# Attention output product with operands cut into high and low halves instead of plain float32

## The diff under test

`pT` becomes `pT_hi` and `pT_lo`, and `v_t` becomes `v_hi` and `v_lo`. ScalarE's copies out of PSUM now write the rounded high halves. VectorE gets eight new subtractions for `pT_lo` (128 x 768 each) and four for `v_lo` (128 x 512 each), with their places in its list. `attend` is now six rounded products: four with `pT_hi`, then a wait for `pT_lo`, then two with it. The scores stay plain float32.

```diff
-        pT = sb("pT", [P, 3 * 2 * P])
+        pT_hi, pT_lo = cut_pair("pT", [P, 3 * 2 * P])
-        v_t = sb("v_t", [P, KT, NG * D])
+        v_hi, v_lo = cut_pair("v", [P, KT, NG * D])
...
# TensorE: values, turn_probs, project
-                    pe.wait_ge(v_done, n)
+                    pe.wait_ge(v_lo_done, n)
...
-                    pe.wait_ge(pT_done, g)
+                    pe.wait_ge(pT_lo_done, g)
...
             def attend(g):
-                pe.wait_ge(pT_done, g + 1)
+                pe.wait_ge(pT_hi_done, g + 1)
                 if g:
                     pe.wait_ge(o_lo_done, g)
                 if g % 4 == 0:
-                    pe.wait_ge(v_done, 2 * (g // 4) + 2)
+                    pe.wait_ge(v_lo_done, 2 * (g // 4) + 2)
                 at = slice(g * D, (g + 1) * D)
-                nc.tensor.matmul(psO[:], v_t[:, 0, at], pT[:, 0:4 * P], start=True, stop=False)
-                nc.tensor.matmul(psO[:, 2 * P:4 * P], v_t[:, 1, at], pT[:, 4 * P:6 * P], start=False,
-                                 stop=True).then_inc(o_mm, 1)
+                tiles = ((psO[:], slice(0, 4 * P)), (psO[:, 2 * P:4 * P], slice(4 * P, 6 * P)))
+                for t, (dst, cols) in enumerate(tiles):
+                    nc.tensor.matmul(dst, v_hi[:, t, at], pT_hi[:, cols], start=t == 0, stop=False)
+                    nc.tensor.matmul(dst, v_lo[:, t, at], pT_hi[:, cols], start=False, stop=False)
+                pe.wait_ge(pT_lo_done, g + 1)
+                for t, (dst, cols) in enumerate(tiles):
+                    mm = nc.tensor.matmul(dst, v_hi[:, t, at], pT_lo[:, cols], start=False, stop=t == 1)
+                mm.then_inc(o_mm, 1)
...
# VectorE
+            def v_low(n):
+                at = slice(n // 2 * QUARTER, (n // 2 + 1) * QUARTER)
+                low(v_hi_done, n + 1, v_lo[:, n % 2, at], bank_v[n], v_hi[:, n % 2, at], v_lo_done)
+            def pT_low(g):
+                low(pT_hi_done, g + 1, pT_lo[:], psT[:].rearrange("p a b -> p (a b)")[:, 0:6 * P], pT_hi[:], pT_lo_done)
...
             normalise_probs(0)
+            v_low(0)
             cut(1)
+            v_low(1)
             cut(1)
             for i in range(NG):
                 todo = pieces_to(TO_CUT[i]) - n_cut[0]
+                pT_low(i)
                 if i + 1 < NG:
                     row_max(i + 1)
                 cut(min(2, todo))
                 if i + 1 < NG:
                     normalise_probs(i + 1)
                 o_low(i)
+                if i < 2:
+                    v_low(i + 2)
                 cut(todo - min(2, todo))
...
# ScalarE
-                high(v_mm, n + 1, v_t[:, n % 2, n // 2 * QUARTER:(n // 2 + 1) * QUARTER], bank_v[n], v_done)
+                high(v_mm, n + 1, v_hi[:, n % 2, n // 2 * QUARTER:(n // 2 + 1) * QUARTER], bank_v[n], v_hi_done)
-                high(pT_mm, g + 1, pT[:], psT[:].rearrange("p a b -> p (a b)")[:, 0:6 * P], pT_done)
+                high(pT_mm, g + 1, pT_hi[:], psT[:].rearrange("p a b -> p (a b)")[:, 0:6 * P], pT_hi_done)
```

More of the change, by code:

```diff
@@ L209, in build_program @@
         k_mm, k_done = sem("k_mm"), sem("k_done")
-        v_mm, v_done = sem("v_mm"), sem("v_done")
+        v_mm, v_hi_done, v_lo_done = sem("v_mm"), sem("v_hi_done"), sem("v_lo_done")
         q_mm, q_sb_done, qT_mm = sem("q_mm"), sem("q_sb_done"), sem("qT_mm")
@@ L214, in build_program @@
         exp_done, rinv_done, prob_done = sem("exp_done"), sem("rinv_done"), sem("prob_done")
-        pT_mm, pT_done = sem("pT_mm"), sem("pT_done")
+        pT_mm, pT_hi_done, pT_lo_done = sem("pT_mm"), sem("pT_hi_done"), sem("pT_lo_done")
         o_mm, o_hi_done, o_lo_done = sem("o_mm"), sem("o_hi_done"), sem("o_lo_done")
@@ L466, in project @@
                 if g == 0:
-                    pe.wait_ge(v_done, 4)
+                    pe.wait_ge(v_lo_done, 4)
                 mm = three_each(psW[:], [(o_hi[g % 3][:, h, :], o_lo[g % 3][:, h, :],
@@ L834, in late_k_out, with v_high @@
                 copy(k_t[:, g:g + 2, :], two).then_inc(k_done, 2)
-            def v_out(n):
-                high(v_mm, n + 1, v_t[:, n % 2, n // 2 * QUARTER:(n // 2 + 1) * QUARTER], bank_v[n], v_done)
+            def v_high(n):
+                high(v_mm, n + 1, v_hi[:, n % 2, n // 2 * QUARTER:(n // 2 + 1) * QUARTER], bank_v[n], v_hi_done)
             def q_out(g):
@@ L857, in exponentials, with pT_high @@
                                          accum_out=rsum[:, i:i + 1]).then_inc(exp_done, 1)
-            def pT_out(g):
-                high(pT_mm, g + 1, pT[:], psT[:].rearrange("p a b -> p (a b)")[:, 0:6 * P], pT_done)
+            def pT_high(g):
+                high(pT_mm, g + 1, pT_hi[:], psT[:].rearrange("p a b -> p (a b)")[:, 0:6 * P], pT_hi_done)
             def o_high(g):
@@ L885, in _ @@
             k_out(2)
-            v_out(0)
+            v_high(0)
             k_out(3)
             cut(1)
-            v_out(1)
+            v_high(1)
             q_turn_out(1)
@@ L895, in _ @@
                 todo = pieces_to(TO_CUT[i]) - n_cut[0]
-                pT_out(i)
+                pT_high(i)
                 if i < 2:
@@ L905, in _ @@
                 if i < 2:
-                    v_out(i + 2)
+                    v_high(i + 2)
                 cut(todo - min(2, todo))
```

## The program it belongs to

```python
# x: (4, 256, 512); 32 query heads and 8 key/value heads of width 128, latent width 32 a head
h = layernorm(x)
q = (h @ Wq.T) per head                       # 32 heads
kc, vc = h @ Wk_down.T, h @ Wv_down.T         # latents
k, v = (kc @ Wk_up.T), (vc @ Wv_up.T)         # 8 heads, each used by 4 query heads
scores = q @ k.T / sqrt(128), causal mask
attn = softmax(scores)
out = attn @ v                                # <- the product that the change touches
x = x + layernorm(out @ Wo.T)
h = layernorm(x)
# 16 experts of width 128, top 2 of each token, and a shared feed-forward of width 512
x = x + layernorm(moe(h) + shared(h))
```

## Baseline

| | |
|---|---|
| median of 3 runs | 168.63 us (168.56 to 189.23) |
| profiled execution, slowest core | 168.44 us |
| span of the profiled core | 166.7 us (cores 165.3 to 166.7) |
| TensorE busy | 157.2 us, 94% |
| TensorE weight loads | 126.0 us, 76% |
| VectorE busy | 125.8 us, 75% |
| ScalarE busy | 113.8 us, 68% |
| chain that ended last | TensorE 70%, VectorE 17%, issue 4%, ScalarE 4%, DMA 2% |
| plain float32 product, first part (line 459), 16 instructions | 592 ns each, as recorded |
| plain float32 product, second part (line 460), 16 instructions | 379 ns each, as recorded |

### Its profile

How to read it: one execution, slowest core, us unless ns; L and a number is a source line. 1 busy time by engine, 2 the same in 40 slices (tenths; PEclk the granted TensorE clock), 3 DMA queues, 4 the chain that set the end, 5 groups by cost and what they waited for, 6 DMA issues and landing times.

```text
span 166.7 us, 2359 instructions; the slowest of 8 cores (165.3 to 166.7 us)
## 1 busy us (share of the span) xinstructions
PE 157.2 (94%) x778; PEld 126.0 (76%) x778; DVE 125.8 (75%) x304; ACT 113.8 (68%) x211; POOL 3.9 (2%) x12
## 2 busy tenths in 40 slices
PE   6898998999999899999999999999999999999970
PEld 6795986677686678787787878798777878888750
DVE  1468682449539497878879698988889999999934
ACT  3146572799577897878796987982466777768500
POOL 1111000000000000000000000011000000000001
PEclk9999999999999999999999999999999999999996
DMA  5999999950034698999999847691477599994001
GB/s 101 115 387 342 324 317 351 317 197 4 4 90 161 181 305 242 322 330 344 332 322 328 305 143 251 159 295 57 151 226 220 185 309 238 313 308 194 0 2 63
DMA packets 7355, 36.81 MB, mean 221 GB/s; under 512 B 944, under 2 KB 1328, under 8 KB 3888
## 3 DMA queue, kind: packets, MB, share of 16 engines
q1 hardware_dynamic: 7200, 36.54, 70.4%
q10 hardware_dynamic: 144, 0.13, 0.2%
HBM read 36.41 MB, written 0.26 MB: 220 GB/s over the span
## 4 chain that ended last, share of the span: by engine, by line
PE 70%; DVE 17%; issue 4%; ACT 4%; DMA 2%; POOL 1%; DVEq 0%; ACTq 0%
DVE cut_lo L589 9%; PE psQ L318 4%; PE psQ L322 4%; PE psQ L319 4%; PE psS L431 4%; PE psO L459 4%; PE psW L418 3%; PE psW L322 3%; PE psW L319 3%; PE psW L318 3%; PE psS L318 3%; PE psS L319 3%; PE psS L322 3%; PE psX L339 3%; PE psS L430 2%
## 5 line engine op out<-in xcount | busy, mean ns | idle before, releaser
L589 DVE TENSOR_TENSOR cut_lo<-raw,cut_hi 128x1024 fp32r<-128x1024 f32 (+1 forms) x68 | 76.4, 1157 | 12.0 <-ACT cut_hi L802 11.9
L802 ACT ACTIVATE cut_hi<-raw 128x1024 fp32r<-128x1024 f32 (+1 forms) x68 | 65.1, 1004 | 2.8 <-DMA raw<-w_q 2.2
L318 PE MATMUL psS<-cut_hi,xT_hi 128*128 128x512 f32 x40 | 16.1, 402 | 0.2 <-ACT xT_hi L802 0.2
L339 PE MATMUL psX<-ident 128*128 128x128 f32 x94 | 14.3, 324 | 1.6 <-POOL ident L296 1.6
L319 PE MATMUL psS<-cut_lo,xT_hi 128*128 128x512 f32 x40 | 15.8, 395 | 0.0
L322 PE MATMUL psS<-cut_hi,xT_lo 128*128 128x512 f32 x40 | 15.5, 395 | 0.0
L856 ACT ACTIVATE probs<-probs,nmax 128x128 f32<-128x128 f32 (+1 forms) x32 | 14.1, 444 | 1.9 <-DVE nmax L641 1.9
L637 DVE CUSTOM_DVE_ANT_0 probs<-psS,mask 128x128 f32<-128x128 f32 (+1 forms) x32 | 10.0, 353 | 7.1 <-issue 6.9
L339 PEld LDWEIGHTS psX<-ident 128*128 128x128 f32 x94 | 14.1, 239 | 1.7 <-POOL ident L296 1.6
L318 PE MATMUL psQ<-cut_hi,xT_hi 128*128 128x512 f32 x32 | 14.0, 438 | 0.1
L318 PE MATMUL psW<-cut_hi,o_hi 128*128 128x512 f32 x32 | 13.5, 422 | 0.0
(11 more groups left out here) (141 smaller groups left out, 278.1 us busy)
## 6 DMA issues: line engine op xcount, KB each, us to landing
raw<-w_gu SPq DMA_DIRECT2D x10, 1024.0 KB, 6.5
raw<-w_o SPq DMA_DIRECT2D x8, 1024.0 KB, 13.3
raw<-w_q SPq DMA_DIRECT2D x7, 1024.0 KB, 14.4
raw<-w_dn SPq DMA_DIRECT2D x10, 512.0 KB, 6.2
raw<-w_q SPq DMA_DIRECT2D x4, 256.0 KB, 9.0
raw<-w_lat SPq DMA_DIRECT2D x4, 256.0 KB, 8.8
raw<-w_k SPq DMA_DIRECT2D x1, 1024.0 KB, 13.7
raw<-w_v SPq DMA_DIRECT2D x1, 1024.0 KB, 16.1
```

Source lines behind the costliest of these rows:

```text
L318: nc.tensor.matmul(dst, hi_l, hi_r, start=start and n == 0, stop=False)
L339: nc.tensor.matmul(psX[:, 0:P], ident[:], ident[:], start=True, stop=True)
L589: nc.vector.tensor_tensor(cut_piece(cut_lo, c, q), raw_piece(c, q), fp(cut_piece(cut_hi, c, q)), ALU.subtract).then_inc(cut_done, 1)
L802: return nc.scalar.activation(dst, src, ACT.Copy)
```

## A guess before measuring

TensorE was taken to set the attention loop's pace, with VectorE's new work fitting in full groups. 1.8 - 0.1 - 0.7 = 1.0 us gained, so 168.6 - 1.0 = 167.6 us, range 166.3 to 169.3.

## On the chip

Change in run time: -1.0%.

| | before | changed |
|---|---|---|
| median | 168.62 us | 167.36 us |
| profiled core | 166.7 us span | 164.9 us span |
| TensorE busy | 157.2 us | 154.1 us |
| VectorE busy | 125.8 us | 134.3 us |
| ScalarE busy | 113.8 us | 113.9 us |

The ratio of the changed kernel to the one before is 0.9899, with a 95% interval of 0.9875 to 0.9923: 1.0% faster. The medians are over all 20 executions of each kernel; the ratio leaves out those in which some cores were slowed, up to 186.95 us in the changed kernel.

What follows compares the result with a forecast made beforehand.

Steps and rivals of the forecast that it cites:

- The product would save 0.23 us a group, 1.8 us in all: Attention loop, TensorE: six rounded passes cost 1.06 us against 1.29 us, 0.23 us less a group, 1.8 us over eight.
- VectorE's new 0.95 us would fit into a full group: Full attention group: VectorE's 7.77 us plus a 768-column subtraction of 0.95 us makes 8.7 us, fitting into 9.07 us.
- The row maxima would move by about 0.4 us and slack would take it up: Attention groups, VectorE: the subtraction delays the row maxima by about 0.4 us, taken up by slack before the next transposes.
- The low half would be ready once the four passes with the high half had run: Attention product on TensorE: the low half is ready after the four high passes; no size of wait given.
- The end of attention would take 0.8 us back: Short group near the end: VectorE's extra work pushes the tail by about 0.7 us; another 0.1 us is subtracted.
- The feed-forward part would only shift: Feed-forward part after attention: not touched by the change, so it should only shift in time.
- The strongest way to the other side: Attention loop: probability transposes wait about 0.4 us in each group, the tail 1 us; 2.4 us more, 171.0 us.

## Afterwards

### Why the prediction was right, and where a term was off

The forecast was 167.6 us, 1.8 us gained on TensorE and 0.8 us given back at the end of attention; measured were 167.36 us against 168.62 before. The forecast of 1.0 us was low, if anything: the medians differ by 1.26 us and the ratio of undisturbed executions stands for 1.7.

**The main cause.** The changed kernel is 1.0% faster (ratio 0.9899, 0.9875 to 0.9923) because TensorE sets the pace of the attention loop, which runs over eight groups of heads, and its attention output product got shorter: 1.04 us a group in three rounded passes against 1.29 us in plain float32. A full group went from 9.30 to 9.03 us, and from the first row maxima to the layernorm after attention the loop went from 80.0 to 78.6 us on every core. With the product alone put back to plain float32, and all the new work of VectorE kept, a full group took 9.30 us again, that stretch took 80.1 us, and the kernel took 1.0022 (0.9972 to 1.0072) of the time before.

**The product would save 0.23 us a group, 1.8 us in all.** The product itself saved 0.25 us, and the group as a whole 0.27. Seven groups brought the transposes of the last one forward by 1.80 us. The sum of 1.8 us was met, though it counted eight groups: behind the last transposes the chain that ended last runs over the cuts of ScalarE and VectorE in the kernel before, and over VectorE alone in the changed one, not over the eighth product. That product saved nothing in any case: it took 1.55 us, for a reason told below.

**VectorE's new 0.95 us would fit into a full group.** Right. The transposes of the last group began 70.45 us after the first row maxima with the eight subtractions in place and 70.46 us after them in a run without the eight, so up to there they cost nothing. VectorE's work was 8.46 us a group rather than the 8.7 that the prediction summed, because recorded durations overlap: an instruction recorded with 0.95 us held the engine for 0.87. With each subtraction done twice a group took 9.33 us and VectorE waited for no other engine; the room was about 0.57 us, and one more subtraction of 0.87 us was enough to hand the pace to VectorE.

**The row maxima would move by about 0.4 us and slack would take it up.** The slack did take it up, but that the number fits is a coincidence. On one core the last row maxima were negated 4.60 us before the last transposes in the kernel before (67.65 and 72.25 us after the first maxima) and 4.20 us before them in the changed one (66.25 and 70.45). Most of these 0.4 us is the shorter product, which TensorE runs between the two: with the eight subtractions left out the distance was 4.35 us (66.11 and 70.46). The subtraction itself moved the maxima by 0.15 us; idle time ahead of them and between them took the rest of its 0.87. TensorE had no gap in a full group, so it never waited for them there.

**The low half would be ready once the four passes with the high half had run.** Right in the full groups, wrong in the last one. There, on the core that was looked at, TensorE waited 0.39 us for VectorE's subtraction, and the product took 1.55 us, more than the 1.29 of plain float32. VectorE was later still: it worked without a wait up to the statistics of the layernorm at 108.04 us, while TensorE had finished the projection and turned to the transposes that keep it busy at 107.70.

**The end of attention would take 0.8 us back** (0.7 us for VectorE's work, and 0.1 us whose source it didn't name). Mis-sized: it took 0.36 us. The step that failed is the one that sized VectorE's room by the stretch between the last two products, where it was busy for 7.07 of 7.45 us and one subtraction more wouldn't fit, and by the 0.82 us of waiting ahead of the last cuts. Neither of the last two subtractions falls between those products: in the changed kernel they start at 93.57 and 102.04 us, the products at 94.82 and 101.95. On one core, from the transposes of the last group but one (group 6) to the statistics of the layernorm the kernel before needed 109.35 - 92.72 = 16.63 us and the changed one 108.04 - 91.29 = 16.75, although VectorE had 2 x 0.87 = 1.74 us more to do there. All but 0.12 us of it fell into idle time of that stretch: the 0.82 us that the prediction counted, the 0.56 us ahead of the row maxima that it didn't count here, and shorter pieces. The other 0.24 us of the loss is what TensorE saved between those transposes and the ones of group 7 (8.84 against 8.60 us). It no longer reaches the end: in the kernel before, VectorE waited ahead of its last cuts for ScalarE, which had waited for the transposes of group 7; in the changed one VectorE works without such a wait from 91.30 us, where the transposes of group 6 begin, to the statistics. With the subtractions left out of the last two groups alone, the stretch from the first maxima to the layernorm took 78.18 to 78.30 us over the eight cores, against 78.54 to 78.63 in the changed kernel and 78.17 to 78.29 with all eight left out: the tail is where they cost, and only there. So the gain inside the loop was 1.80 - 0.36 = 1.44 us and not the 1.0 that was forecast.

**The feed-forward part would only shift.** Right: 56.85 us from the statistics to the end before, 56.86 after, on the same core.

**The strongest way to the other side**, transposes that wait 0.4 us in each group for VectorE, did not come: full groups followed each other at 9.03 us with TensorE busy throughout.

What stays loose is the last 0.3 us: the ratio of 0.9899 of 168.62 us is 1.7 us (1.3 to 2.1), the loop shows 1.44 us, and the time up to the first row maxima varies by over 1 us from core to core in both kernels. As 1.44 us lies inside the interval, the runs don't say whether there is a rest to explain.

### What to carry to other kernels

This case suggests that a plain float32 product on TensorE is worth splitting into three rounded passes where TensorE sets the pace and the engine that makes the low halves has room for one more subtraction in each round; here that was 0.25 us gained against 0.87 us of work on VectorE, hidden in a round of 9.03 us with about 0.57 us left over. Look for the room in each stage by itself: the 81% that VectorE showed over the span hid both the full groups, which had enough, and the last two, which were 0.12 us short. At the end of a stage the saving of the last rounds doesn't count if another engine closes the stage.

### What the runs showed of the hardware

A VectorE subtraction of 128 x 768 out of PSUM is recorded with 0.95 us, but two of them back to back started 0.87 us apart, and a pair of 128 x 1024 cuts recorded with 2.35 us held the engine for 2.27. The page "Perfetto Trace Analysis" of the Trainium skill, section "DVE / Act Engine Instruction (TENSOR_ADD, Activation, etc)", puts the recorded end at the acknowledged write, later than the point from which the next instruction may begin to read; the trace agrees, with 0.08 us between the next start and the recorded end. For a sum of an engine's work over a round, the distance from start to start is the term to use.

A rounded 512-column pass took 0.233 us on this chip at a granted clock of 1.00, against 0.86 us for a plain float32 product of 512 columns: a ratio of 3.7. So three passes cost 81% of the float32 product (1.04 of 1.29 us).
